# Gated graph network with attention: the first step's node operand split straight from the normalised x

## What was changed

For k = 0 the node operand isn't made from `split` any more. ScalarE writes the high part (`nodes[..., 0]`, float16) and a float32 copy (`first_nodes`, in the buffers of `hT`) from the normalised x, and GpSimd subtracts one from the other into the low part. ScalarE also writes the high part of the first state (`split[..., 0]`), which VectorE's cast wrote. GpSimd does the subtractions of the second turn's sets after the products of steps (0, 2, 1) and (1, 0, 0). A drain is added on VectorE behind the first split.

```diff
@@ tensor, step
-            for part, ready in ((0, hi_ready), (1, lo_ready)):
-                pe.wait_ge(ready, c + 1)
-                for g in range(G):
-                    inst = nc.tensor.transpose(turn_b[s][part][:, graph(g)], split[s][:, part, graph(g)], w["ident16"][:])
-                inst.then_inc(nodes_mm, 1)
+            for part in range(2):
+                if k > 0:
+                    pe.wait_ge((hi_ready, lo_ready)[part], (turned_before(t, k, s) if part == 0 else c) + 1)
+                    for g in range(G):
+                        inst = nc.tensor.transpose(turn_b[s][part][:, graph(g)], split[s][:, part, graph(g)],
+                                                   w["ident16"][:])
+                    inst.then_inc(nodes_mm, 1)
+                elif part == 0:
+                    pe.wait_ge(first_ready, t * STREAMS + s + 1)
+                else:
+                    pe.wait_ge(lo_ready, c + 1)
...
             for part in range(2):
-                pe.wait_ge(nodes_ready, 2 * c + part + 1)
+                if k > 0:
+                    pe.wait_ge(nodes_ready, 2 * turned_before(t, k, s) + part + 1)
+                else:
+                    pe.wait_ge((first_nodes_hi, first_nodes_lo)[part], t * STREAMS + s + 1)
@@ scalar
             if m >= STREAMS:
                 act.wait_ge(zh_ready, number(m // 2 - 1, 0, m % 2) + 1)
+                act.wait_ge(r_mm, last_step(m - STREAMS))
+            nc.scalar.activation(split[m % 2][:, 0, :], r_b[m % 2][:], ACT.Relu)
             nc.scalar.activation(first[m % 2][:], r_b[m % 2][:], ACT.Relu).then_inc(first_ready, 1)
+
+        def take_first_nodes(m):
+            act.wait_ge(norm.z_ready, G * (GRU + m + 1))
+            if m >= STREAMS:
+                act.wait_ge(agg_mm, last_step(m - STREAMS))
+            nc.scalar.activation(nodes[m % 2][:, 0, :], z_of(norm, GRU + m), ACT.Relu).then_inc(first_nodes_hi, 1)
+            nc.scalar.activation(first_nodes[m % 2][:], z_of(norm, GRU + m), ACT.Relu).then_inc(first_nodes_ready, 1)
...
         def run(take_next):
+            take_first_nodes(0)
             take_first(0)
-            take_nodes(0, 0, 0)
...
                 if (k, s) == (0, 0):
+                    if t == 0:
+                        take_first_nodes(1)
                     take_first(t * STREAMS + 1)
...
-                if then:
+                if then and then[1] > 0:
                     take_nodes(*then)
-                else:
+                elif then and t < then[0]:
+                    take_first_nodes(then[0] * STREAMS)
+                elif then and t > 0:
+                    take_first_nodes(t * STREAMS + 1)
+                elif not then:
                     take_next()
@@ vector, halve
-            nc.vector.tensor_copy(split[s][:, 0, :], h_of(k, s)[:]).then_inc(hi_ready, 1)
-            dve.wait_ge(hi_ready, c + 1)
+                nc.vector.tensor_copy(split[s][:, 0, :], h_of(k, s)[:]).then_inc(hi_ready, 1)
+                dve.wait_ge(hi_ready, turned_before(t, k, s) + 1)
@@ vector, run
             halve(0, 0, 0)
+            dve.drain()
             aggregate(nc, dve, norm, GRU + 1)
@@ gpsimd
+        def first_nodes_low(m):
+            pool.wait_ge(first_nodes_ready, m + 1)
+            nc.gpsimd.tensor_tensor(nodes[m % 2][:, 1, :], first_nodes[m % 2][:], nodes[m % 2][:, 0, :],
+                                    ALU.subtract).then_inc(first_nodes_lo, 1)
+
         def run(mask):
             for s in range(STREAMS):
                 inverse_root(nc, pool, norm, w, GRU + s)
+                first_nodes_low(s)
...
+                if k == STEPS - 1 and s == 1 and t < TURNS - 1:
+                    first_nodes_low((t + 1) * STREAMS)
+                if k == 0 and s == 0 and t > 0:
+                    first_nodes_low(t * STREAMS + 1)
```

More of the change, by code:

```diff
@@ L295, in weights, with gated_graph @@
     return parts
-def gated_graph(nc, mk, io, w, x_sb, adj, norm, wt, banks):
+def gated_graph(nc, mk, io, w, x_sb, adj, norm, wt, first_nodes, banks):
     sb2, sem = mk.sb2, mk.sem
@@ L314, in gated_graph @@
     A_ready, first_ready = sem("A_ready"), sem("first_ready")
+    first_nodes_hi, first_nodes_lo = sem("first_nodes_hi"), sem("first_nodes_lo")
+    first_nodes_ready = sem("first_nodes_ready")
     hi_ready, lo_ready, nodes_mm, nodes_ready = (sem(k) for k in ("hi_ready", "lo_ready", "nodes_mm", "nodes_ready"))
@@ L325, in number, with turned_before @@
         return (t * STEPS + k) * STREAMS + s
+    def turned_before(t, k, s):
+        return (t * (STEPS - 1) + k - 1) * STREAMS + s
     def following(t, k, s):
@@ L460, in take_first @@
                 act.wait_ge(zh_ready, number(m // 2 - 1, 0, m % 2) + 1)
+                act.wait_ge(r_mm, last_step(m - STREAMS))
+            nc.scalar.activation(split[m % 2][:, 0, :], r_b[m % 2][:], ACT.Relu)
             nc.scalar.activation(first[m % 2][:], r_b[m % 2][:], ACT.Relu).then_inc(first_ready, 1)
+        def take_first_nodes(m):
[4 more added lines that the diff above has]
+            nc.scalar.activation(first_nodes[m % 2][:], z_of(norm, GRU + m), ACT.Relu).then_inc(first_nodes_ready, 1)
         def take_nodes(t, k, s):
             for part in range(2):
-                act.wait_ge(nodes_mm, number(t, k, s) * 2 + part + 1)
+                act.wait_ge(nodes_mm, turned_before(t, k, s) * 2 + part + 1)
                 nc.scalar.activation(nodes[s][:, part, :], turn_b[s][part], ACT.Copy).then_inc(nodes_ready, 1)
         def run(take_next):
+            take_first_nodes(0)
             take_first(0)
-            take_nodes(0, 0, 0)
             for t, k, s in ORDER:
@@ L1789, in program @@
             wt = weights(nc, maker(early, "wt"), io, w, banks)
-            gru = gated_graph(nc, maker(early, "gru"), io, w, x_sb, adj, norm, wt, banks)
+            gru = gated_graph(nc, maker(early, "gru"), io, w, x_sb, adj, norm, wt, hT, banks)
             att = additive_attention(nc, maker(early, "att"), w, x_sb, adj, links, norm, hT, hT_ready, gru, banks)
```

## The computation

```python
h = jnp.maximum(_layernorm(x, axis=-1), 0.0)
# _L0_gnn_ref: x is h, adj is 128 x 128 per graph
A = (adj != 0).astype(x.dtype)
for i in range(3):
    m = jnp.einsum('bnd,de->bne', h, weight[i])
    aggr = jnp.einsum('bst,bsd->btd', A, m)
    h = _gru_cell(aggr, h, w_ih, w_hh, b_ih, b_hh)   # r, z: sigmoid; n: tanh
# (1 - z) * n + z * h
x = x + h
```

## The kernel as it stood

| | before |
|---|---|
| median of 3 | 233.64 us |
| fastest | 233.42 us |
| profiled execution, its own time | 233.75 us |
| span of its slowest core | 232.0 us |
| PE busy | 207.5 us (89%) |
| DVE busy | 186.8 us (81%) |
| ACT busy | 145.2 us (63%) |
| POOL busy | 69.5 us (30%) |
| PE / DVE / ACT / POOL busy, 24 to 39 us | 14.22 / 14.18 / 9.35 / 4.84 us of 15.00 |
| the same, 46 to 60 us | 13.84 / 12.31 / 10.03 / 3.81 us of 14.00 |

### One profiled run, no edit

One profiled execution on the slowest core, in us unless ns is written; L12 is line 12 of the kernel. 1 busy time (PEld: TensorE's weight loads), 2 busy tenths in 40 slices (PEclk: granted clock), 3 DMA queues, 4 the chain that ended last, 5 costly groups with the idle time before them and its releaser, 6 DMA issues.

```text
span 232.0 us, 5912 instructions; the slowest of 8 cores (229.7 to 232.0 us)
## 1 busy us (share of the span) xinstructions
PE 207.5 (89%) x2304; PEld 133.0 (57%) x2304; DVE 186.8 (81%) x564; ACT 145.2 (63%) x312; POOL 69.5 (30%) x69
## 2 busy tenths in 40 slices
PE   7989999999999887779899999978989999999960
PEld 3444544565444455558785666645656766876760
DVE  3699999898889697688888997866766689778883
ACT  4146566666666565888978767487645466556650
POOL 4012232322275742111123210099800120130262
PEclk9999999999999999999999999999999999999996
DMA  5980000000000000000000032120000000000112
GB/s 135 296 263 24 0 0 0 3 1 0 3 0 1 0 3 0 0 0 3 3 0 3 1 93 70 48 71 3 3 6 3 3 4 3 0 1 3 45 58 77
DMA packets 4251, 7.13 MB, mean 31 GB/s; under 512 B 640, under 2 KB 2432, under 8 KB 4096
## 3 DMA queue, kind: packets, MB, share of 16 engines
q1 hardware_dynamic: 4224, 6.76, 10.1%
HBM read 4.14 MB, written 1.05 MB: 22 GB/s over the span
## 4 chain that ended last, share of the span: by engine, by line
PE 54%; DVE 25%; ACT 7%; issue 6%; DMA 3%; POOL 3%; DVEq 1%; SPq 0%; POOLq 0%
PE bankG L1548 3%; PE bankF L1311 3%; DMA wt_gru_pack<-in_gru_pack 3%; DVE norm_stats L121 2%; DVE norm_z L156 2%; PE bankH L1548 2%; DVE gru_state L581 2%; DVE gru_kept L575 2%; PE bankH L1322 2%; PE bankD L376 2%; PE bankA L1196 2%; DVE h L156 2%; DVE gru_split L508 2%; PE bankE L376 2%; PE bankA L376 1%
## 5 line engine op out<-in xcount | busy, mean ns | idle before, releaser
L145 POOL TENSOR_TENSOR norm_rstd<-norm_vareps,minus_half 128x4 f32<-128x4 f32 x16 | 16.4, 1023 | 52.8 <-DVE norm_vareps L131 52.8
L598 POOL TENSOR_TENSOR gru_zh<-gru_z,gru_state 128x512 f32<-128x512 f32 x8 | 10.2, 1270 | 24.7 <-ACT gru_z L481 24.7
L156 DVE TENSOR_SCALAR norm_z<-x_sb,norm_mv,norm_rstd 128x128 f32<-128x128 f32 x48 | 15.0, 374 | 0.5 <-POOL norm_rstd L145 0.5
L121 DVE BATCH_NORM_STATS2 norm_stats<-x_sb 128x6 f32<-128x128 f32 x64 | 13.9, 279 | 1.6 <-DMA x_sb<-in_x 1.4
L145 POOL TENSOR_TENSOR ffn_norm_rstd<-ffn_norm_vareps,minus_half 128x4 f32<-128x4 f32 x4 | 4.1, 1024 | 30.0 <-DVE ffn_norm_vareps L131 30.0
L1468 POOL TENSOR_TENSOR ffn_rstd<-ffn_vareps,minus_half 128x4 f32<-128x4 f32 (+1 forms) x5 | 4.9, 980 | 19.1 <-DVE ffn_vareps L1673 19.0
L1548 PE MATMUL bankG<-pack,ffn_hidden 128*128 128x128 f32 x80 | 10.0, 280 | 0.5 <-ACT ffn_hidden L1581 0.5
L478 ACT ACTIVATE gru_r<-bankD,b_rz 128x512 f32<-128x512 f32 x6 | 4.1, 687 | 9.9 <-PE bankD L376 9.9
L1548 PEld LDWEIGHTS bankG<-pack,ffn_hidden 128*128 128x128 f32 x80 | 9.6, 191 | 1.2 <-DVE ffn_y L1653 0.9
L598 POOL TENSOR_TENSOR gru_zh<-gru_z,gru_first 128x512 f32<-128x512 f32 x4 | 5.1, 1266 | 17.2 <-ACT gru_z L481 17.2
L1311 PE MATMUL bankF<-attn_probs,v 128*17 128x128 f32 x256 | 10.1, 276 | 0.0
(11 more groups left out here) (387 smaller groups left out, 773.1 us busy)
## 6 DMA issues: line engine op xcount, KB each, us to landing
pack<-in_pack SPq DMA_DIRECT2D x1, 1030.5 KB, 10.4
x_sb<-in_x SPq DMA_DIRECT2D x4, 256.0 KB, 9.7
adj<-in_adj SPq DMA_DIRECT2D x4, 256.0 KB, 10.1
attn_turned<-barred SPq DMA_DIRECT2D x8, 96.0 KB, 2.1
out<-ffn_xo SPq DMA_DIRECT2D x3, 256.0 KB, 2.0
wt_gru_pack<-in_gru_pack SPq DMA_DIRECT2D x1, 579.0 KB, 6.7
attn_turned<-barred SPq DMA_DIRECT2D x8, 64.0 KB, 2.0
row_pack<-in_row_pack SPq DMA_DIRECT2D x1, 384.0 KB, 12.8
```

The costliest lines, as they stand in the source:

```text
L121: nc.vector.bn_stats(norm.stats[i % 2][:, g, :], x[:, graph(g)])
L145: nc.gpsimd.tensor_tensor(norm.rstd[s][:], norm.vareps[s][:], w["minus_half"][:], ALU.pow).then_inc(norm.rstd_ready, 1)
L156: nc.vector.tensor_scalar(z[:, graph(g)], x[:, graph(g)], norm.mv[s][:, g, 0:1], norm.rstd[s][:, g:g + 1], ALU.subtract, ALU.mult).then_in ...
L598: nc.gpsimd.tensor_tensor(zh[s][:], z[s][:], h_of(k, s)[:], ALU.mult).then_inc(zh_ready, 1)
```

## On the chip

Run time went up by 1.9%.

The changed kernel took 237.69 us against 233.53 us before, a ratio of 1.0188 (95% interval 1.0162 to 1.0213): slower by 1.9%. One of the four runs before was in the slow state (251.99 us): it counts in the median of 233.53 us and is left out of the ratio.

What follows compares the result with a forecast made beforehand. The prediction took TensorE as almost without gaps in the recurrent stage, so a late aggregation operand stops both streams. Terms 0.8 + 1.75 + 1.5 = 4.05 us, later stages shifting along, gave 237.7 us, range 235.6 to 239.4.

Steps and rivals of the forecast that it cites:

- The aggregation waits for GpSimd: Turn boundary: GpSimd makes the low part after its product, delaying the aggregation's second half 1.25 us, then 1.5 us one set on.
- The extra activation at the boundary: Turn boundary: one more ScalarE activation ahead of the last aggregate's copy adds about 0.5 us, within the 1.75 us term.
- The first turn: Set 1 needs four activations before the sigmoid, ending near 18.4, about 1.0 us late, some 0.2 hidden: cost 0.8 us.
- The removed transposes give nothing back: Recurrent stage, TensorE: the removed transposes lie inside the new waits, so they return next to nothing.
- The rival: Aggregation doesn't wait for low parts; four sets' transposes (0.44 us each) come off full TensorE: about 232.7 us; no separate chance.
- VectorE beside GpSimd: VectorE operations may stretch while GpSimd works, but the forecast waits were expected to cover that; no size given.

## Looking back

### Why the forecast of a loss was right, and which of its steps were not

The kernel went from 233.53 to 237.69 us (ratio 1.0188, 1.0162 to 1.0213). The forecast was 237.7 us, a loss of 4.05 us made of three terms: 0.8 us in the first turn, 1.75 us and 1.5 us at the two aggregations behind the turn boundary. Below, a stretch is the time between two ScalarE instructions, the copy of a step's aggregate or a reset gate's sigmoid. The main cause is GpSimd's low part of the node operand: with the subtractions alone left out, the kernel took 235.43 us, and the recurrent stage gave back 2.68 of the 3.56 us that it had lost. That the sum meets the measurement so closely is partly luck: the places that it names measured 0.91, 1.50 and 1.37 us, 3.78 in all, and 0.4 us that it did not name make up for the difference.

**The aggregation waits for GpSimd (right, sized too large).** The forecast said that GpSimd takes its product first and the low part after it, and put the two waits at 1.25 and 1.5 us. The stretches up to the two copies behind these aggregations grew by 1.01 and 1.37 us; in the trace TensorE waits 1.20 us in the middle of each aggregation. The subtraction started as the product ended (49.68 against 49.72 us), as forecast, and took 1.15 us, where I had put 1.27. Close behind the product stands a second cause that the forecast did not have: ScalarE made the float32 copy behind both sigmoids and completed it only at 49.41 us. So the product alone held the subtraction for 0.3 us; moving the copy alone would have gained nothing, by these times; neither was tried alone. With copy and subtraction both moved ahead, the waits were gone. The first stretch grew by 0.2 us less than the wait because the change took a cast off VectorE there: without the subtractions it was 2.99 us against 3.21 before, and with the cast put back as well 3.22.

**The extra activation at the boundary (right on the stretch, half as much in the sum).** The forecast charged 0.5 us for one more ScalarE activation ahead of the last aggregate's copy; the stretch up to the next sigmoid grew by 0.49 us. But the charges do not add up freely. With VectorE's cast put back for the activation, that stretch was as before (8.08 us against 8.07), and the kernel took 238.22 us, no less: in the first turn the cast took 1.00 us beside GpSimd's subtraction, where it takes 0.42, and that ate the gain. Without the subtractions, putting the cast back made the stage 0.29 us shorter: 0.49 us came back in this stretch and 0.23 went into the next one, where VectorE had the cast to do again. So about 0.3 us is what the activation costs net of the cast.

**The first turn (right in size, by another path).** The forecast was 0.8 us, from four activations ahead of the sigmoid that would end near 18.4 us and make it 1.0 us late. They start about 0.5 us apart and ended at 17.99 us; counted from the first copy the sigmoid came 0.58 us later. The stretch grew by 0.69 us, and about 0.2 us more was lost ahead of it. But the sigmoid is not what held it. VectorE splits the new state ahead of its product with the reset gate, the split waits for the first state, and ScalarE writes that behind the two activations on the normalised x. Without subtractions and with the cast back, the sigmoid was only 0.11 us late, the product with the reset gate 0.59 us, and 0.58 us of the stretch stayed. So the two activations on the normalised x set this term, not the second write of the state. No run took one of these two away.

**The removed transposes give nothing back (right).** With the 32 transposes put back and their results unread, the kernel took 237.61 us, and each stretch of the stage was the same within 0.01 us. TensorE did them at 47.52 and 48.17 us and still waited from 49.6 to 50.78 us for GpSimd. The rival, no wait for GpSimd and the transposes off a full TensorE, would have given 232.7 us. It fails even where nobody waits for GpSimd: without the subtractions and with the cast back, the kernel took 235.01 us, and the stretches at the boundary were 8.07, 3.22 and 5.66 us against 8.07, 3.21 and 5.66 before. In the place of the transposes TensorE waited 0.28 us for VectorE's product with the reset gate. Busy was not the same as limiting.

**VectorE beside GpSimd (a step that did not hold in general).** The forecast said that VectorE's operations may stretch while GpSimd works, and that the waits would cover it. For the normalisation at the boundary that held: it took 2.34 us, 1.25 before, and TensorE came to it only 1 us after it was done. Where the waits were gone it did not. With the operands made early the waits for GpSimd vanished, but only 1.53 of about 2.4 us came back, and VectorE's split took 1.65 and 1.11 us in place of 0.69 beside the subtraction. Each time it ended 0.55 us after GpSimd did. Holding GpSimd until the split was done gave 0.69 us splits again and another 0.77 us of the stage, 0.74 of it at the first of the two places. At the second the gain was 0.03 us: there the normalisation stretched instead, from 1.10 to 1.90 us beside GpSimd's product, and delayed ScalarE's activations on it.

The Trainium skill, page "SBUF — State Buffer", section "Who interferes with whom", says that a VectorE instruction with two inputs in SBUF contends with a GpSimd instruction that reads SBUF, that one in a 2-port mode, which a cast can enter, contends too, and that the one that issues second then blocks altogether. The traces here show both kinds contending: the split with two SBUF inputs took 1.65 against 0.69 us, the cast 1.00 against 0.42 us. They show nearly the whole block: the splits ended 0.55 us after the subtraction and the cast 0.27 us, 0.14 and 0.15 us less than they take alone. The same section says that a VectorE instruction with at most one SBUF input, outside the 2-port modes, does not contend. The trace agrees: VectorE's product with the reset gate, which reads one of its two tensors from PSUM, took 0.76 us right beside the held subtraction, its usual time.

What stays open: 0.4 us of the 4.16 are placed neither in the stage nor at the start; behind the stage the two runs differ by 0.26 us, within what the cores of one run differ. The kernel with the transposes put back has the same stage and was 3.69 us slower than the kernel before as run beside it, so some of the 0.4 may not belong to the change. The drain that the change adds on VectorE was not tried by itself.

### What to carry to other kernels

Taking work off the busiest engine pays only if its operand then comes no later. Here 32 transposes were swapped for an operand made behind two sigmoids on ScalarE and a product on GpSimd, and that operand set the time. Even with that operand out of the way nothing came back, as TensorE then waited for VectorE where it had transposed. Read for each wait which queue the operand is made in and what stands ahead of it, and put it into a gap that the trace shows. Work on GpSimd has a second price: look for what VectorE does beside it, and try holding one of the two back if they would overlap. A late start cost 0.74 us less than an overlap in one place here, and made no difference in the other, where GpSimd's later work met another VectorE operation.

### What the runs showed of the hardware

GpSimd subtracted 128 x 512 (float32 minus float16 into float16) in 1.15 us alone; VectorE's like subtraction took 0.69 us. VectorE's took 1.65 us where it began 0.13 us behind GpSimd's, and GpSimd's 1.56 us where it began 0.14 us behind a VectorE addition with two inputs in SBUF (0.67 us). ScalarE read the normalised x from SBUF in 0.61 to 0.63 us and the transposed x from PSUM in 0.58 to 0.60 us, at starts 0.47 to 0.54 us apart. The granted TensorE clock stayed at 0.989 or above on every core in the changed kernel's profile, through the two waits of 1.20 us (1.00 in that stretch).
